# A three-stage graph kernel: counting and mixing rewritten tile by tile, counts in two chunks, eight one-hot buffers, attention sums in the transposed layout

**Trace summary.** The page is one execution under the profiler, slowest core; times in us unless marked ns, Lnnn a source line. Parts: engine busy times, 40 slices in busy tenths (PEclk is TensorE's granted clock), DMA queues, the critical chain, the costliest instruction groups (busy, mean ns, idle before and its releaser), DMA issues.

```text
span 665.6 us, 10959 instructions
## 1 busy us (share of the span) xinstructions
PE 601.1 (90%) x3693; PEld 511.9 (77%) x3693; DVE 391.3 (59%) x1003; ACT 252.1 (38%) x472; POOL 119.5 (18%) x206
## 2 busy tenths in 40 slices
PE   3999777999979997999899999994998888999997
PEld 2959765689956995699668999992565665899997
DVE  4969799754356453767574222218349159567765
ACT  0030104756646663665312323220101500475664
POOL 2000040400000000011117555511001003022110
PEclk9999979899979997999999999996999999799999
DMA  8400000220002300010534999934000001012201
GB/s 210 151 28 0 1 0 0 96 79 2 1 0 89 116 0 0 6 58 2 192 85 125 328 376 359 339 110 133 1 0 1 0 1 47 1 52 93 80 15 38
DMA packets 43385, 53.55 MB, mean 80 GB/s; under 512 B 8020, under 2 KB 34082, under 8 KB 43225
## 3 DMA queue, kind: packets, MB, share of 16 engines
q1 hardware_dynamic: 39364, 46.45, 22.0%
q0 software_dynamic: 2464, 6.56, 3.1%
q10 hardware_dynamic: 1522, 0.09, 0.4%
HBM read 48.53 MB, written 4.56 MB: 80 GB/s over the span
## 4 chain that ended last, share of the span: by engine, by line
PE 53%; issue 20%; DVE 18%; ACT 3%; DMA 2%; POOL 2%; DVEq 0%; POOLq 0%; SPq 0%; ACTq 0%
PE ps L1810 8%; PE ps L1660 6%; PE ps L1669 6%; PE ps L1402 5%; PE ps L1395 4%; PE ps L1839 4%; PE ps L1718 3%; PE ps L1388 3%; PE ps L1546 2%; PE ps L1535 2%; DVE oh_dst L811 1%; POOL gneg L448 1%; PE ps L1591 1%; PE ps L1506 1%; DMA idx<-in_dst 1%
## 5 line engine op out<-in xcount | busy, mean ns | idle before, releaser
L993 DVE CUSTOM_DVE_ANT_0 big<-ps,logc 125x628 f32<-125x628 f32 x60 | 48.7, 811 | 54.1 <-PE ps L1525 51.7
L1402 PE MATMUL ps<-oh_src,oh_dst 125*125 125x314 bf16 x425 | 62.9, 312 | 17.4 <-DVE oh_dst L811 17.4
L1402 PEld LDWEIGHTS ps<-oh_src,oh_dst 125*125 125x125 bf16 x425 | 60.0, 144 | 20.0 <-issue 13.2
L1546 PE MATMUL ps<-vs,big 125*125 125x64 f32 x600 | 72.1, 267 | 0.0
L1546 PEld LDWEIGHTS ps<-vs,big 125*125 125x125 f32 x600 | 71.9, 189 | 0.0
L601 ACT ACTIVATE big<-big,gneg 125x628 f32<-125x628 f32 x60 | 49.2, 820 | 53.3 <-POOL gneg L448 53.3
L644 ACT ACTIVATE big<-ps,b_moe 128x128 f32<-128x128 f32 x100 | 28.6, 369 | 70.9 <-PE ps L1660 70.9
L1145 DVE COPY big<-ps 128x256 f32<-128x256 f32 x25 | 10.6, 425 | 68.0 <-PE ps L1669 47.4
L1535 PE MATMUL ps<-ident,big 125*125 125x125 f32 x300 | 45.8, 283 | 4.8 <-ACT big L608 4.5
L1535 PEld LDWEIGHTS ps<-ident,big 125*125 125x125 f32 x300 | 37.7, 189 | 8.0 <-issue 5.6
L1524 PE MATMUL ps<-parts 128*125 128x314 f32 x120 | 42.5, 363 | 0.0
(11 more groups left out here) (360 smaller groups left out, 1201.2 us busy)
## 6 DMA issues: line engine op xcount, KB each, us to landing
ring<-in_moe_w SPq DMA_DIRECT2D x18, 512.0 KB, 5.9
spare<-in_moe_w SPq DMA_DIRECT2D x16, 512.0 KB, 6.3
ring<-in_ffn_w SPq DMA_DIRECT2D x24, 256.0 KB, 3.3
gw<-in_moe_w SPq DMA_DIRECT2D x8, 512.0 KB, 5.6
gw<-in_gw SPq DMA_DIRECT2D x3, 1024.0 KB
rows<-in_rows SPq DMA_DIRECT2D x1, 2375.0 KB
logc<-in_moe_w SPq DMA_DIRECT2D x4, 512.0 KB, 5.8
big<-in_moe_w SPq DMA_DIRECT2D x4, 512.0 KB, 6.2
```

Of the source, the lines that this page charges most:

```text
L993: dve.tensor_tensor_reduce(out=halves(probs[n % 3]), in0=pair(2 * (n % 2), TP), in1=halves(logc[:, n % NT, :]), scale=0.125, scalar=-3.0e3 ...
L1402: ins = mm(ps[0:TP, t, 0:HALF], oh_dst[:, u, t * TP:(t + 1) * TP], oh_src[:, u, 0:HALF], start=first, stop=last, skip_group_check=not (fir ...
L1546: last = mm(ps[0:TP, 6 + h % 2, t * 64:(t + 1) * 64], probs_T[n % 2][:, s, :], vs[:, s, h * 64:(h + 1) * 64], start=(s == 0), stop=(s == N ...
```

**Starting point.**

| | us |
|---|---|
| median of 3 runs (666.99 to 668.38) | 667.06 |
| the profiled execution, its own time | 667.35 |
| its span in the trace | 665.6 |

**Task.**

```python
xn = _layernorm(x, axis=-1)
x = x + _L0_gnn_ref(xn, edge_index, ...) + _L0_mix_ref(xn[None], ...)[0]

# _L0_gnn_ref: three layers, each
q = (x @ Wq + bq).reshape(N, H, Dh); k = ...; v = ...      # N 625, H 4, Dh 64
score = einsum('ehd,ehd->eh', q[dst], k[src]) / sqrt(Dh)   # per edge
ex = exp(score - segment_max(score, dst)[dst])
alpha = ex / segment_sum(ex, dst)[dst]
out = segment_sum(alpha[:, :, None] * v[src], dst) + x @ Ws + bs
x = relu(batch_norm(out))                                  # not after the last layer

# _L0_mix_ref: linear attention with 8 heads, layer norm, an MLP with gelu, layer norm
```

**Patch.** Counting: the edge tiles are counted in two chunks of 43 and 42 tiles instead of three; the packing of two counts into one number changes its constants for that, and an extra one-hot row in the first tile of a chunk sets an offset. The one-hot buffers are eight instead of four, and all loops over tiles are written out, so that the mixer's pieces stand between single tiles on DVE and PE. The sum of the counts, the mask and the logarithm are split into three column groups (1, 2 and 2 row tiles), placed between the pieces of the first projection.

Attention: the row minimum of the negated score replaces the maximum, so POOL's negation goes away. The probabilities are divided by their row sum in every step (`share`: maximum with a constant, reciprocal, multiplication, on DVE) before they are transposed. The values product has the values as the stationary side (padded with zeros to 128 columns) and 375 or 250 columns of transposed probabilities as the moving side; it is added in PSUM to the skip product, with the result in the transposed layout (`conv_T`). `turn_heads` goes away, and only the last layer is turned back. The batch norm's statistics of the first half of the features are taken inside the steps, and the projection begins with that half. POOL copies three of the four key halves. The loop over layers is written out. One set of expert weights is loaded after the last values product.

```diff
--- before.py
+++ after.py
...
-CHUNKS = [(0, 32), (32, 64), (64, ET)]
+NO_EDGE = 1.0e29
+DEN_MIN = 1.0e-30
+V_PLACE = [(4, 0), (4, D), (5, 0), (5, D), (0, 0)]
+Q_BANK, K_BANK = [0, 2], [4, 6]
+COLS_A = 3 * TP
+REGIONS = [(0, 375), (375, 625)]
+FIELD = 5632
...
+FIRST_UPPER = 2688
+CHUNKS = [(0, 43), (43, ET)]
...
+            def logs(g):
+
+                a, b = COUNTED[g]
+                act.wait_ge(S("counts_out"), 2 * NT + 2 * g + 2)
+                act.activation(logc[:, a:b], count[:, a:b], ACT.Ln, bias=above_zero[:]).then_inc(S("count_ln"), 1)
+
...
+                if i == 0:
+                    logs(0)
+                q_hi(i, 0)
+                q_hi(i, 1)
+                if i == 0:
+                    logs(1)
+                k_hi(i, 0)
+                act.wait_ge(S("g_k"), i * GH + 1)
+                act.activation(k_parts[0][64:128], k_parts[0][0:64], ACT.Copy).then_inc(S("g_k_twice"), 1)
+                if i == 0:
+                    logs(2)
+                k_hi(i, 1)
+                q_hi(i, 2)
+                q_hi(i, 3)
+
...
+            def attention(i):
+                def probs_out(n):
+                    h, t = divmod(n, NT)
+                    act.wait_ge(S("g_turned"), i * STEPS + n + 1)
+                    if h and t == 0:
+                        act.wait_ge(S("g_weighed"), i * WEIGHED + 2 * h - 1)
+                    if h and t == 3:
+                        act.wait_ge(S("g_weighed"), i * WEIGHED + 2 * h)
+                    dst = probs_TA[:, :, t * TP:(t + 1) * TP] if t < 3 else probs_TB[:, :, (t - 3) * TP:(t - 2) * TP]
...
+                        normed(i, 0)
                     if n:
-                        m = n - 1
-                        act.wait_ge(S("g_turned"), i * STEPS + m + 1)
-                        if m >= 2:
-                            act.wait_ge(S("g_pv"), i * STEPS + m - 1)
-                        act.activation(probs_T[m % 2], quads(4), ACT.Copy).then_inc(S("g_probs_T"), 1)
...
-            act.wait_ge(S("gcols_loaded"), 16)
-            project(0)
-            with act.Fori(0, GL - 1) as i:
...
+                    sums_out(i, 1, r)
+                if i < GL - 1:
+                    normed(i, 1)
+
+            act.wait_ge(S("gcols_loaded"), 16 + 16 * GL)
+            for i in range(GL):
...
-            def one_hot(j, u, free):
-                if free is not None:
-                    dve.wait_ge(S("onehot_used"), free)
-                tsc(oh_src[:, u, 0:HALF], node_ids[:, 0:HALF], idf[:, 2, bass.ds(j, 1)], idf[:, 3, bass.ds(j, 1)],
+            dve.wait_ge(S("ids_ready"), 3)
+
+            def one_hot(j):
+
+                u = j % HOT_BUFFERS
+                if j >= HOT_BUFFERS:
+                    dve.wait_ge(S("onehot_used"), j - HOT_BUFFERS + 1)
+                tsc(oh_src[u][0:TP, 0:HALF], node_ids[:, 0:HALF], idf[:, 2, j:j + 1], idf[:, 3, j:j + 1],
                     ALU.is_equal, ALU.mult)
-                tsc(oh_dst[:, u, 0:N], node_ids[:], idf[:, 1, bass.ds(j, 1)], None, ALU.is_equal)\
+                tsc(oh_dst[u][0:TP, 0:N], node_ids[:], idf[:, 1, j:j + 1], None, ALU.is_equal)\
                     .then_inc(S("onehot_ready"), 1)
 
...
+            def count_sums(g):
+
+                a, b = COUNTED[g]
                 dve.wait_ge(S("counts_out"), 2 * NT)
-                own.step(tt(lows[0], lows[0], lows[1], ALU.add))
-                own.step(tt(uppers[0].bitcast(F32), uppers[0], uppers[1], ALU.add))
-
...
-            edges(0, 1)
-            four(CHUNKS[1][0] // 4)
+                stt(out=count_lo[:, a:b], in0=lows[0][:, a:b], scalar=2.0 * FIRST_UPPER * FIELD, in1=lows[1][:, a:b],
+                    op0=ALU.add, op1=ALU.add).then_inc(S("counts_out"), 1)
+                tt(count_hi[:, a:b], uppers[0][:, a:b], uppers[1][:, a:b], ALU.add).then_inc(S("counts_out"), 1)
...
+            def log_counts(g):
+                a, b = COUNTED[g]
+                dve.wait_ge(S("count_floor"), g + 1)
+                dve.wait_ge(S("count_ln"), g + 1)
+                stt(out=logc[:, a:b], in0=logc[:, a:b], scalar=8.0, in1=no_edge[:, a:b],
+                    op0=ALU.mult, op1=ALU.add).then_inc(S("logc_ready"), 1)
+
...
+            masks(0)
+            count_sums(1)
+            count_sums(2)
             dve.wait_ge(S("cols_loaded"), 16)
             for k in range(2):
                 tsc(bn_v[:, k * 2 * E1:(k + 1) * 2 * E1], c("v1" if k == 0 else "v2", 0, 2 * E1), 1e-3, None, ALU.add)\
                     .then_inc(S("bn_var"), 1)
...
+            def share(i, n):
+
+                dve.wait_ge(S("g_exp"), i * STEPS + n + 1)
+                z = slice(n, n + 1)
+                own.link(tsc(gden[:, z], gden[:, z], DEN_MIN, None, ALU.max))
+                own.link(dve.reciprocal(gden[:, z], gden[:, z]))
+                tsc(probs[n % 3], probs[n % 3], gden[:, z], None, ALU.mult).then_inc(S("g_shares"), 1)
...
+                        dve.wait_ge(S("logc_ready"), 1 + (n + 1) // 2)
                     dve.wait_ge(S("g_scores"), i * STEPS + n + 1)
                     if n >= 3:
                         dve.wait_ge(S("g_turned"), i * STEPS + n - 2)
-                    dve.nop(nofuse=True)
-
                     dve.tensor_tensor_reduce(out=halves(probs[n % 3]), in0=pair(2 * (n % 2), TP),
-                                             in1=halves(logc[:, n % NT, :]), scale=0.125, scalar=-3.0e38,
-                                             op0=ALU.add, op1=ALU.max, accum_out=gmax[:, n:n + 1])\
+                                             in1=halves(logc[:, n % NT, :]), scale=-0.125, scalar=NO_EDGE,
+                                             op0=ALU.add, op1=ALU.min, accum_out=gneg[:, n:n + 1])\
...
+                    if n == 0:
+                        for h in (2, 3):
+                            q_lo(i, h)
+                        for h in (2, 3):
+                            k_low(i, h)
+                        for t in range(4):
+                            v_in(i, t)
+                        share(i, 0)
                     if n == 1:
-                        dve.wait_ge(S("g_rows_read"), i * NT + NT)
-                    if n % NT == 3 and n > NT:
-                        head_out(n // NT - 1)
-                    if last_layer and n in fillers:
+                        v_in(i, 4)
+                    elif n:
+                        share(i, n - 1)
+                    if not last_layer:
+                        if n == 15:
+                            for r in range(2):
+                                stats_of(0, r)
+                            moments(0)
+                        if n == 17:
+                            affine(0)
+                    elif n in fillers:
                         fillers[n]()
-                if last_layer:
-                    z = slice(0, (GH - 1) * 64)
-                    own.step(tt(x_R[:, :, z], x_R[:, :, z], h_R[:, :, z], ALU.add))
-                    head_out(GH - 1)
+                share(i, STEPS - 1)
+                if not last_layer:
+                    for r in range(2):
+                        stats_of(1, r)
+                    moments(1)
+                    affine(1)
...
+            def count_tile(j):
+
+                u, k = j % HOT_BUFFERS, 0 if j < CHUNKS[0][1] else 1
+                first, last = j == CHUNKS[k][0], j == CHUNKS[k][1] - 1
...
-                    ins = mm(ps[0:TP, t, 0:HALF], oh_dst[:, u, t * TP:(t + 1) * TP], oh_src[:, u, 0:HALF],
+                    if first and k:
+                        pe.wait_ge(S("counts_out"), t + 1)
+                    ins = mm(ps[0:TP, t, 0:HALF], oh_dst[u][0:p, t * TP:(t + 1) * TP], oh_src[u][0:p, 0:HALF],
                              start=first, stop=last, skip_group_check=not (first or last))
                 ins.then_inc(S("onehot_used"), 1)
-                return ins
-
...
+            def count_tiles(a, b):
+                for j in range(a, b):
+                    count_tile(j)
 
             pe.wait_ge(S("ident_ready"), 1)
-            edges(0)
+            count_tiles(0, 29)
+            turn("n0", n_R, 5)
+            count_tiles(29, 31)
...
+                proj_T(0, Q_BANK[0], 0, 0)
+                proj_T(128, Q_BANK[1], 0, 0)
+                if i:
+                    pe.wait_ge(S("g_probs_T"), i * STEPS)
+                proj_T(0, K_BANK[0], 1, 0)
+                if i:
+                    pe.wait_ge(S("g_out"), i * 4)
+                proj_T(128, K_BANK[1], 1, 0)
+                if i:
+                    pe.wait_ge(S("g_next"), i * NC2)
+                proj_T(0, Q_BANK[0], 0, 1).then_inc(S("g_q_done"), 1)
+                proj_T(0, K_BANK[0], 1, 1).then_inc(S("g_k_done"), 1)
+                proj_T(128, Q_BANK[1], 0, 1).then_inc(S("g_q_done"), 1)
+                proj_T(128, K_BANK[1], 1, 1).then_inc(S("g_k_done"), 1)
...
+            def skip(i, m, r):
+
+                a, b = REGIONS[r]
+                if m:
+                    pe.wait_ge(S("g_out"), i * 4 + r + 1)
```

(164 more changed lines are left out.)

516 lines of the change are left out of this document (237 added, 279 removed).

**Predicted.** The prediction took DVE to set the end of counting and mixing, and PE's work in the steps to stay the same. Terms: 667 - 19 - 15 + 15 = 648 us, leaning to 646, range 625 to 664.

**After the run.** Faster: a run takes 3.1% less time than it did.

The changed kernel takes 647.63 us (median of 4, 646.92 to 649.98) against 667.72 us of the kernel before: ratio 0.9693, 95% interval 0.9656 to 0.9729. The forecast was 646 us.

The account below looks back on a forecast made before the run.

Parts of the forecast that it names:

- Counting and mixing: Stage before the first attention step: first step starts some 22 us earlier, longer DVE work within it takes 3 back, -19 us.
- one chunk's evacuation: In counting: the change drops it; part of the some 22 us earlier start, no size of its own.
- a tail of count sums, mask and logarithm that hides behind the projection: End of counting on DVE, 101.6 to 123.8 us before the change: most of it would be hidden behind the projection.
- the 11.3 us that it read behind that tail: Opening of the first layer, before the change: time from the tail's end until the first score row is reduced.
- Transitions: Between layers, last reduction to first transposition: about 22 us instead of 31.3, less 2 for skip product; -7.5 us twice, -15.
- 2 us for the skip product: Between layers: 2 us of skip product move into the steps, taken off each transition's gain.
- Steps: Attention steps: PE's work stays the same, DVE gains a share per step; with statistics and last layer's fillers, +15 us.
- 0.15 us in each of 60 steps: Attention steps: cost of the share, which fills DVE's spare time and stands between reduction and transposition.
- 6 us for statistics and fillers: Attention steps: statistics and the last layer's fillers find no idle DVE any more, 6 us added.
- scaling a longer row gave 360: The share's multiplication of 628 columns on DVE: 0.36 us, taken from the row of 3140 columns.
- The strongest case for the other side: Reduction, exponential, share and transposition set the step: 0.7 us more on 60 steps, 42 lost against 34 gained, 675 us; slower 0.10.
- The lean from 648 to 646 us: Whole kernel: the sum gave 648 us, lowered to 646 since the early halves may hide more.

**Why the prediction came out nearly right.**

The main cause of the 20 us is the counting and mixing stage with the opening of the first layer, which is 20.0 us shorter by the two traces. The rewritten attention is worth almost nothing in sum: its transitions between layers win 11.0 us, and the division of the probabilities by their row sum, which moved into every step (the share), loses as much. With the division alone left out, the kernel took 636.6 us instead of 647.6 us, and the steps became 11.1 us shorter.

All times are cut at the score reductions, one instruction per attention step: the opening ends at the third reduction of layer 1, a layer's steps run from there to its last reduction, and a transition from there to the third reduction of the next layer.

**Counting and mixing, forecast -19 us, measured -20.0 us.** The sum was right, partly by luck: the first reduction came 25.3 us earlier where 22 was forecast, the first steps took 5.3 us of it back where 3 was forecast, and two of the causes were not in the prediction at all. It spoke of one chunk's evacuation and of a tail of count sums, mask and logarithm that hides behind the projection. (Of the 11.3 us that it read behind that tail, 10.9 lie before the reduction, from 123.78 to 134.71 us.) The runs give three causes, by the time of the third reduction (119.82 us):

- The edge lists' load, which the prediction left out. They land at 3.4 us instead of 8.3 us, because one list goes first on SyncE's queue and the large loads wait for both. With the old order put back in the changed kernel every later point came 3.9 to 4.0 us later (651.6 us in all). In the kernel before, the new order alone gave 3.0 us by the medians (664.6 against 667.6 us); in the one execution traced, the first reduction moved by only 1.8 us. How much of the gain needs the rest of the change stays open.
- Eight one-hot buffers with the tile-by-tile placement that needs them, also left out: with four buffers and the one-hots placed to match, the first and the third reduction came 6.9 us later (653.9 us in all).
- The split tail, which it did name: with the sums, mask and logarithm in one piece instead of three, the third reduction came 6.1 us later. But 2.5 us of that come back in the steps, so that 3.6 us last.

These make 16.9 of the 20.0 us (3.9 + 6.9 + 6.1), if they add up. For the 3.1 us left, more work than that is gone from VectorE (the sums of the first two chunks, 3.4 us in the trace before, and a pass of 1.8 us for the maximum), and TensorE's granted clock differs too, 0.83 from 80 to 100 us before and 1.00 in the changed kernel. No run isolated any of these, so this part stays argued.

**Transitions, forecast -15 us, measured -11.0 us.** The step from the last reduction to the first transposition was put at 22 us instead of 31.3 (less 2 us for the skip product, which makes 7.3 us and was rounded to 7.5); it took 25.8. By the trace the mis-sized term lies at its beginning: 24 instructions of the last head's values product, 3.66 us, are left behind the last transposition. The last piece of the batch norm's statistics starts only behind them, 9.0 us after the start of the last reduction, and the projection at 170.37 us, 8.3 us after it; from there the projection runs without a pause. No run moved these 24 instructions, so this is a reading of the trace.

The reason why there is a gain at all was seen rightly: with the projection waiting for both halves of the features, the stretch from last to third reduction was 33.8 and 32.9 us, no better than before the change (32.7 and 33.1), and the kernel took 659.8 us. Half of the projection runs during the other half's statistics. The prediction had no term for TensorE's clock, which stays up with the early half: the same 32 projection instructions took 10.3 us before the change (granted clock 0.83 from 180 to 200 us), 11.2 us without the early half (0.79 from 175 to 187 us) and 8.6 us in the changed kernel (1.00). By these figures some 1.6 us of the 5.3 us that the first transition won may lie there.

**Steps, forecast +15 us, measured +9.2 us.** The cause was named rightly, the share on DVE between reduction and transposition. Its price was made of 0.15 us in each of 60 steps and 6 us for statistics and fillers (other work of the last layer on DVE between its steps). In layer 2 the steps became 1.8 us longer, statistics included, which is 0.11 us for each of the 17 from the third reduction to the last. Layer 1 lost 2.5 us more in its opening steps, the last layer with its fillers 1.2 us more than layer 2. So the 6 us were the term that was too large. The share alone costs 11.1 us over the three stretches, since without it the steps are 1.9 us shorter than before the change; the part of the clock in layer 1 is in this figure.

The multiplication takes 547 ns where scaling a longer row gave 360: 1795 ns for 3140 columns hold a fixed part. It shows in the mask, with 489 ns for 628 columns and 810 ns for 1256, which leaves some 170 ns that do not grow with the columns. The Trainium skill ("VectorE: DVE Perf Modes", the perf-mode tier table) has a tensor_scalar in fp32 at twice the rate of a tensor_tensor; the trace agrees by the differences, with 321 ns for 628 more columns of the mask against 328 ns for 314 more of a tensor_tensor addition (478 to 806 ns).

The strongest case for the other side, 0.7 us per step from the chain of reduction, exponential, share and transposition, did not come: TensorE waited 9.9 us for the share in 20 of 60 steps and never over 1.3 us; in the other steps it was still at other matmuls.

**The sum.** -19 against -20.5 in the traces: the transitions were put 4 us too well and the steps about 6 us too badly, which nearly cancels. The forecast was better than its terms, and that is luck. The lean from 648 to 646 us had its reason in the early halves, which hid less than forecast and not more.

**A part that no term had: TensorE's clock.** In the opening of the first layer TensorE waits 1.8 us for the value bias and 1.2 us for a share; from 121.5 to 127 us the granted clock is 0.50, the lower of the two levels (1.2 GHz), and a group of five transpositions takes 1.41 us instead of 0.71 to 0.81. The Trainium skill ("TensorE: Matmul & The Clock Gate", "What's actually happening") lists 1.2 and 2.4 GHz as the two states of this clock; the 0.50 over the whole window agrees. The steps of layer 1 take 42.2 us against 39.7 in layer 2, and with the tail of the counts in one piece, where the clock stays at 1.00 in these steps and no log counts fall into the fourth step, they take 39.7 as well. The clock and the log counts changed together there, so their shares of the 2.5 us are not told apart.

**What to carry to other kernels.**

Cut both traces at the same repeated instruction before explaining a sum: here a rewrite that looks like a gain everywhere won 20 us in one stage and almost nothing in the other. Idle time of an engine does not hide a division that stands between two engines that wait for each other: DVE's 54.1 us of idle time before the reductions were there because it waited for TensorE (51.7 us of them), and the division put into the steps cost 11 us. Look at the first microseconds: a small load that everything waits for, issued beside large ones, cost 4 us that passed through to the end.

**What was not expected of the hardware.**

A lower granted clock added to a delay three times: 11.23 instead of 8.64 us for the same 32 projection instructions after a pause of 3.65 us, five transpositions in 1.41 us instead of 0.81 after waits of 1.8 and 1.2 us, and, in one traced execution of the kernel before with its edge lists loaded first, a 4.3 us earlier start of which only 1.8 us were left, with the clock at 0.73 where it had been 0.99. The same work so took up to 2.6 us longer, by what TensorE had done before it. A tensor_scalar with a scalar per partition took 547 ns for 628 columns, and one with constants 489 ns.
